# Attention and expert layer on 8 cores: the mask of every second head added by TensorE instead of VectorE

## The edit

The first head of a pair is masked as before. For the second head TensorE opens the sum in its PSUM bank with a product of the 128x128 unit matrix and the mask tile (384 columns, bf16), and the scores' product is added to it. VectorE then adds one mask, takes the second head's maximum, and then the first's. ScalarE takes the second head's exponential first, TensorE transposes the second head first, and the waits on the exponentials' count follow this order: the scores of the first head wait for the second of the two exponentials of the pair that held the bank.

```
 attn_scores:
         for h in range(2):
             if n >= 2:
-                e.wait_ge(s_ex, 2 * (n - 2) + h + 1)
+                e.wait_ge(s_ex, 2 * (n - 2) + 2 - h)
...
+            if h == 1:
+                if n < 2:
+                    e.wait_ge(q_msk, 16 * 3)
+                m0 = min(t, 2) * W3
+                e.matmul(bank[:, 0:W3], t_identb[:], t_masks[:, m0:m0 + W3],
+                         start=True, stop=False)
             mm = e.matmul(bank[:, 0:whole * 128], ...
-                          start=True, stop=True)
+                          start=(h == 0), stop=(h == 0 or whole == 3))
...
 attn_prob_t:
-        for h in range(2):
-            e.wait_ge(s_ex, 2 * n + h + 1)
+        for h in (1, 0):
+            e.wait_ge(s_ex, 2 * n + 2 - h)
 attn_exp:
-        for h in range(2):
-            e.wait_ge(s_tt, 2 * n + h + 1)
+        for k in range(2):
+            h = 1 - k
+            e.wait_ge(s_tt, 2 * n + k + 1)
 attn_mask_max:
+        e.wait_ge(s_sc, 2 * n + 1)
+        e.tensor_tensor(s_in, s_in, m_in, op=ALU.add).then_inc(s_mk, 1)
+        for h in (1, 0):
+            if h == 1:
+                e.wait_ge(s_sc, 2 * n + 2)
+            else:
+                e.wait_ge(s_mk, n + 1)
+            e.reduce_max(t_nmax[:, b + h:b + h + 1], p_s[b + h][:, 0:W3], axis=AX.X,
                          negate=True).then_inc(s_tt, 1)
```

More of the change, by code:

```diff
@@ L396, in attn_scores @@
                               t_kring[r0:r0 + 64, fc * KVW:fc * KVW + (3 - whole) * 128],
-                              start=True, stop=True)
+                              start=(h == 0), stop=True)
             mm.then_inc(s_sc, 1)
@@ L536, in attn_exp @@
         t, fc = n // 8, n % 8
-        for h in range(2):
-            e.wait_ge(s_tt, 2 * n + h + 1)
-            if n >= 3 and h == 0:
+        for k in range(2):
+            h = 1 - k
+            e.wait_ge(s_tt, 2 * n + k + 1)
+            if n >= 3 and k == 0:
                 e.wait_ge(s_pt, n - 2)
-            if n >= 16 and h == 0:
+            if n >= 16 and k == 0:
                 e.wait_ge(s_rd, 4 * (t - 2) + fc // 2 + 1)
@@ L598, in attn_mask_max @@
         m0 = min(n // 8, 2) * W3
[L599 to L610, removed]
+        b = (n % 2) * 2
+        s_in, m_in = p_s[b][:, 0:W3], t_masks[:, m0:m0 + W3]
+        if n >= 16:
+            s_in = s_in.rearrange("p (b k) -> p b k", b=3)[:, 0:3:2, :]
+            m_in = m_in.rearrange("p (b k) -> p b k", b=3)[:, 0:3:2, :]
+        e.wait_ge(s_sc, 2 * n + 1)
[6 more added lines that the diff above has]
+            e.reduce_max(t_nmax[:, b + h:b + h + 1], p_s[b + h][:, 0:W3], axis=AX.X,
                          negate=True).then_inc(s_tt, 1)
```

## The computation

```
# x: (2, 8192, 1024); 16 heads of 64; causal, window of 256
qkv = x @ W_attn + b_attn;  q, k, v = split(qkv)
scores = einsum('bhtd,bhsd->bhts', q, k) / sqrt(64)
scores = where((j <= i) & (j >= i - 256), scores, -inf)
out = softmax(scores) @ v;  x = layernorm(x + out @ W_proj + b_proj)
...
e = argmax(softmax(x @ Wr.T));  inter = gelu(x @ W1[e] + b1[e])     # 8 experts
x = layernorm(layernorm(inter @ Wo + bo + x) * gamma + beta)
```

## Where the time went without the edit

| | |
|---|---|
| time, median of 3 runs | 1294.12 us (1287.42 to 1296.05) |
| profiled execution, its own time | 1295.67 us |
| its span, slowest core (core 3) | 1294.1 us; the cores from 1253.5 to 1294.1 |
| TensorE matmul busy | 1041.6 us (80%) |
| VectorE busy | 873.1 us (67%) |
| ScalarE busy | 701.9 us (54%) |
| granted clock, mean of the cores | 0.927 to 0.944 |

### Profiler output for the unedited kernel

How to read it: one execution, slowest core, us unless ns; L and a number is a source line. 1 busy time by engine, 2 the same in 40 slices (tenths; PEclk the granted TensorE clock), 3 DMA queues, 4 the chain that set the end, 5 groups by cost and what they waited for, 6 DMA issues and landing times.

```text
span 1294.1 us, 36289 instructions; the slowest of 8 cores (1253.5 to 1294.1 us)
## 1 busy us (share of the span) xinstructions
PE 1041.6 (80%) x11129; PEld 751.4 (58%) x11129; DVE 873.1 (67%) x1715; ACT 701.9 (54%) x1757; POOL 245.9 (19%) x286
## 2 busy tenths in 40 slices
PE   0487899899989987631579999999999999997661
PEld 0265565565656554421567777777777777777210
DVE  0037888888888888731137787777877777773584
ACT  0134454554555454400666666666666666665695
POOL 3010021111112111217100011111111100003365
PEclk9998999999999997675689999999999999999875
DMA  9990223133332128544476799999999988888523
GB/s 161 202 217 14 53 64 67 50 70 66 80 67 67 50 50 156 106 105 174 127 131 106 132 174 166 170 158 159 153 176 159 157 145 136 141 149 181 196 114 130
DMA packets 43976, 161.10 MB, mean 124 GB/s; under 512 B 9360, under 2 KB 10512, under 8 KB 35600
## 3 DMA queue, kind: packets, MB, share of 16 engines
q0 software_dynamic: 26560, 126.79, 54.2%
q1 hardware_dynamic: 17232, 32.01, 8.3%
HBM read 220.55 MB, written 27.13 MB: 191 GB/s over the span
## 4 chain that ended last, share of the span: by engine, by line
PE 55%; DVE 14%; issue 12%; DMA 7%; ACT 7%; another core or an unknown queue 2%; ACTq 2%; DVEq 1%; SPq 1%; POOL 1%; POOLq 0%
PE p L1005 23%; PE p L1026 15%; DVE nmax L610 3%; DMA ones<-ones_bf 3%; ACT junk L1115 3%; DVE p_s L606 2%; DVE probT L570 2%; PE p_misc L464 2%; PE p_misc L446 2%; PE p_av L423 2%; DVE xn L635 2%; PE p_pt L407 2%; PE p_f L353 1%; DMA xg<-xg_scratch 1%
## 5 line engine op out<-in xcount | busy, mean ns | idle before, releaser
L1087 ACT ACTIVATE ht<-p,b1t 128x128 f32 x736 | 269.2, 372 | 186.1 <-PE p L1005 142.5
L1178 DVE TENSOR_TENSOR y<-p,y 128x1024 f32<-128x1024 f32 x208 | 254.7, 1224 | 110.8 <-PE p L1026 106.7
L547 ACT ACTIVATE prob<-p_s,nmax 128x384 bf16<-128x384 f32 x256 | 146.4, 577 | 206.6 <-DVE nmax L610 206.6
L1026 PE MATMUL p<-wo,ht 128*128 128x512 bf16 x896 | 230.0, 379 | 3.1 <-ACT ht L1087 1.4
L1165 DVE COPY wcopy<-wring 128x1024 bf16 x368 | 139.1, 421 | 86.1 <-PE p L1005 71.8
L1005 PE MATMUL p<-xgT_a,wring 128*128 128x128 bf16 x2048 | 142.3, 221 | 20.8 <-ACT xgT_a L1108 16.6
L1005 PEld LDWEIGHTS p<-xgT_a,wring 128*128 128x128 bf16 x2048 | 127.9, 99 | 48.5 <-issue 22.1
L1005 PEld LDWEIGHTS p<-xgT_a,wcopy 128*128 128x128 bf16 x2048 | 122.0, 98 | 23.4 <-issue 3.2
L1005 PE MATMUL p<-xgT_a,wcopy 128*128 128x128 bf16 x2048 | 130.8, 219 | 2.8 <-issue 2.8
L610 DVE TENSOR_REDUCE nmax<-p_s 128x1 f32<-128x384 f32 x256 | 129.9, 548 | 0.1
L1005 PE MATMUL p<-xgT_b,wcopy 128*128 128x128 bf16 x1792 | 116.0, 224 | 6.5 <-issue 4.0
(11 more groups left out here) (144 smaller groups left out, 1366.5 us busy)
## 6 DMA issues: line engine op xcount, KB each, us to landing
wring<-w_steps POOLq DMA_DIRECT2D x64, 1024.0 KB
xn<-x_own SPq DMA_DIRECT2D x16, 512.0 KB, 3.6
xn<-beta POOLq DMA_DIRECT2D x16, 512.0 KB, 5.3
xe_scratch<-xn SPq DMA_DIRECT2D x16, 512.0 KB, 2.9
wo<-wo_pairs POOLq DMA_DIRECT2D x16, 512.0 KB, 19.1
xg_scratch<-x1b SPq DMA_DIRECT2D x23, 256.0 KB, 30.6
xg<-xg_scratch SPq DMA_DIRECT2D x23, 256.0 KB
xT<-x_t POOLq DMA_DIRECT2D x9, 512.0 KB, 8.9
```

What stands on the lines that cost most here:

```text
L547: e.activation(t_prob[:, p0:p0 + W3], p_s[m0][:, 0:W3], AF.Exp, bias=t_nmax[:, m0:m0 + 1], accum_out=t_den[:, d0:d0 + 1]).then_inc(s_ex, 1)
L1026: mm = e.matmul(p_y[u % 2][:, half * 512:(half + 1) * 512], piece(2 * g + i2, t), t_wo[:, c0:c0 + 512], start=(i2 == 0), stop=(i2 == 1))
L1087: e.activation(h_out, p_win(n), AF.Gelu, bias=b_in).then_inc(s_gel, 1)
L1178: e.tensor_tensor(y, p_y[u % 2], y, op=ALU.add).then_inc(s_ya, 1)
```

## Timing with the edit

About level: a run takes 0.4% more time than it did.

The changed kernel takes 1298.42 us (median of 21 runs) against 1294.16 us before (21 runs). The ratio is 1.004, 95% interval 1.0022 to 1.0058: slower by 0.4%, some 5 us. The profiled execution took 1296.59 us at a span of 1295.0 us on the slowest core, core 4.

The account below looks back on a forecast made before the run. The prediction took TensorE and VectorE to share the limit from about 130 to 500 us. With +2 us in the middle (21 - 19), -4 us behind 494 us and the expert stage untouched, it forecast 1291 us, range 1273 to 1305.

Parts of the forecast that it names:

- TensorE and VectorE share the limit from 130 to 500 us: Middle stretch, about 130 to 500 us: TensorE busy 76.7 of 84 us, VectorE 72.3, so both set the limit.
- What the change adds to TensorE, 0.164 us a pair and 21 us in all: Middle stretch: one more product of 384 columns a pair, priced like the score products, 21 us for 128 pairs.
- TensorE has no idle time to hide added work in: Middle stretch: TensorE has no idle time of its own, so the added products' 21 us count in full.
- What VectorE's relief gives back, 19 us in the middle: Middle stretch: VectorE's shorter run returns three quarters of TensorE's 26 us of waits, 19 us.
- the 55 us of the forecast: VectorE's work: one mask sum of 428 ns less for each of 128 pairs, 55 us.
- the 26 us that the waits gave as the upper bound: Middle stretch: TensorE's waits, 18 of 260 us, scaled to some 370 us, the most that relief can return.
- The balance: Middle stage: 21 us of added TensorE work less 19 us of relief, +2 us.
- the last pairs, behind 494 us, would gain 4 us: Behind 494 us, VectorE's chain sets the pace: some 15 pairs gain 0.27 us each, -4 us.
- The strongest way to slower: First head's scores wait for the second exponential, 0.1 us a pair: 1314 us; slower by over 1% had chance 0.14.

## Looking back

### Why the prediction was wrong

The prediction was 1291 us, slightly faster; the kernel is slower by 0.4%, 5 us. The main cause is that the mask product was put between two score products that had run side by side on TensorE; that made it cost 0.53 us a pair, not 0.16. With the same product issued ahead of both, and nothing else changed but the wait for its bank, the kernel takes 1267.7 us, a ratio of 0.983 to before (0.977 to 0.989), instead of 1298.4 us.

- **That TensorE and VectorE share the limit from 130 to 500 us** was right. VectorE's relief brings time, and TensorE's load costs it: with the relief alone (the mask product left out) the kernel took 1270.9 us, with the load alone (both masks still added by VectorE) 1317.8 us, against 1295.1 us for the kernel before in the same runs.
- **What the change adds to TensorE, 0.164 us a pair and 21 us in all**, is the step that failed. The 0.164 us is the busy time of 146 score products, 23.9 us, divided by their number, and it was taken as a price that holds wherever a product stands. In fact the two heads' score products, on rows 0 to 63 and 64 to 127 of the array, ran at the same time: 0.27 us for both up to the next instruction, where two of 384 columns one behind the other would have needed 0.32. In the changed kernel the three products take 0.80 us. The added 0.53 us are 0.16 for the mask's columns, 0.16 because the score products no longer run together, and 0.21 for two more changes between 64 and 128 rows at 0.10 to 0.11 us each. A product of only 8 columns in the same place, in the kernel before, already brought 0.37 us a pair and a time of 1309.2 us. Over 128 pairs the change costs TensorE 68 us of its time at full clock, not 21. Ahead of both heads the same product costs what was forecast: weighing, mask and scores take 0.70 us there, against 0.54 for weighing and scores before.
- **That TensorE has no idle time to hide added work in** failed too. From 90 us to the last weighing of the kernel before it was idle for 61.6 of 464 us (core 5), and of the 68 us of load put on the kernel before, only 25 reached the end of its attention stage. On that core 30 us went into idle time that the profile shows; some 10 us more don't show as idle, perhaps because the ends of products are modelled.
- **What VectorE's relief gives back, 19 us in the middle**, was a little low. With the mask product left out, the stretch from the weighing of the ninth pair to that of the sixteenth from the end takes 346.8 us instead of 369.9 (means of the cores), 23 us less and within the 26 us that the waits gave as the upper bound. Another 4 us came ahead of it, which the forecast left out, and 3 us behind it; together the last copy starts 31 us earlier (519.7 against 550.5 us). That is so although VectorE lost less work than the 55 us of the forecast: its mask sums fell from 100.6 us busy (255 of them) to 56.5 (128), 44 us, as two of them back to back had overlapped in part.
- **The balance** is then -31 us for the relief and +39 us for the parted products on top of it (519.7 to 559.0 us), +8.5 us at the end of the attention stage. With the mask product first the second term is 7 us (519.7 to 526.9), though TensorE has 21 us more to do than without it. So with the product at the forecast's own price the stage ends 24 us earlier, where the forecast's sum has 2 us: 14 us of that difference are load that it took in full (7 us instead of 21), the other 8 us relief that it took too low (31 us instead of 23). That the measured 1298 us lies near the forecast of 1291 us is luck: the parted products' cost was too low (+39 us against +21) and the relief too, and the two errors partly cancelled.
- **That the last pairs, behind 494 us, would gain 4 us** failed with the same step. From the weighing of the sixteenth pair from the end to that of the last it is 56.1 us before and 56.6 us in the changed kernel (means of the cores), but 51.2 us with the mask product ahead of both heads and 52.9 us without it. The granted clock goes down to 0.54 there, so a difference of a microsecond or two says nothing. The sum of the forecast also charged the product of these 15 pairs twice, once in the 21 us for 128 pairs and once here, 2.4 us.
- **The strongest way to slower**, the first head's scores waiting on the second exponential of the pair that held the bank, was not what happened. TensorE's idle time ahead of the score products that an exponential ended is 1.6 us in the whole changed kernel, and the kernel without the mask product, with the same order of exponentials, gains 2%. The page's line of the score products of the changed kernel (busy us, mean ns, idle before and its releaser):

```profile
L397 PE MATMUL p_s<-kring,q_t 64*128 64x384 bf16 (+2 forms) x256 | 82.8, 325 | 2.5 <-ACT prob L554 1.6
```

The Trainium skill, in "TensorEngine Tiling (Array Packing)", section Key Properties, has both halves of this: different tiles of the array work in parallel, and "Changing tiling mode (not just tile) drains the TensorE". The traces agree, with 0.27 us for two products on 64 rows and about 0.10 us for each change. The Trainium skill, in "TensorE: Matmul & The Clock Gate", Part 3, also gives some 4 ns for each further tile of such a group; here a pair's joint length is 0.34 us against 0.33 us of a single product, which is one step of the last digit shown and does not speak against it.

What stays open: the attention stage of the profiled execution ends 8.5 us later, the time rises by 5.2 us, with an interval of some 2 us to either side. In three other kernels the two agree better (-24 us at the end of the attention stage and -23 us by the ratio with the mask product first, +25 and +24 with the load alone, +15 and +17 with the 8 columns), in the one without the mask product they don't (-31 and -26). Whether the expert stage gives back some of it, or the one execution differs from the median, isn't shown. It isn't shown either whether a change of rows costs 0.10 us because the load of the weights can't run ahead, or because the products ahead must end first and the load waits for the same; in every run the two come together.

### What to carry to other kernels

In these runs products on different 64 rows of the array run side by side only while no product on all rows stands between them; an added product on all rows belongs ahead of or behind the group, not in it. Before pricing an added product, read the start-to-start times of its neighbours in order of time: a group's busy time divided by its count shows neither the overlap that the product will break nor the changes of rows around it. And when an engine's work is moved to TensorE in a stage where both are near their limit, price both halves alone; here -31 and +39 us were hidden in a difference of 0.4%.

### What the runs showed of the hardware

- A change between products on 64 and on 128 rows costs TensorE 0.10 to 0.11 us at full clock (granted 1.00, the 2.4 GHz level): a product of 8 columns between two on 64 rows holds 0.11 us, and six weighing products hold 0.17 us ahead of a product on 128 rows and 0.27 us ahead of one on 64.
- Two products of 384 columns on different halves of the rows take 0.27 us together, with one such change, and 0.27 us each when parted.
- At a change of rows the load of the weights (0.09 to 0.10 us) starts only with its product: the loader sat idle for 23.2 us before the 128 mask products between the heads, and for 3.4 us before the same products behind the weighing, which is on all rows too.
- TensorE, busy 402.4 of 464 us of the attention stage, could take up 43 of 68 us of added work (means of the cores) before the stage grew longer.
